# Early GpSimd gathers started in the step-placing stage and spread over both matrix stages, with bins and scaled nodes made elsewhere

**Trace summary.** How to read it: one execution, slowest core, us unless ns; L and a number is a source line. 1 busy time by engine, 2 the same in 40 slices (tenths; PEclk the granted TensorE clock), 3 DMA queues, 4 the chain that set the end, 5 groups by cost and what they waited for, 6 DMA issues and landing times. The chain is left out here.

```text
span 9575.4 us, 238056 instructions
## 1 busy us (share of the span) xinstructions
PE 7694.8 (80%) x57908; PEld 6931.7 (72%) x57909; DVE 6697.5 (70%) x21652; ACT 2774.4 (29%) x9024; POOL 5308.3 (55%) x5451
## 2 busy tenths in 40 slices
PE   0058888888477777777758879999996999999998
PEld 0047777777366666666647779999994999999997
DVE  5368888888688888888879933333334777777776
ACT  0035555555233333333312200000001333333332
POOL 3667777777277777777736500000003777777775
PEclk7589999999699999999979989999996999999999
DMA  3222222222277777778734367777772555555554
GB/s 108 88 69 58 57 58 58 57 58 59 59 243 244 243 243 239 242 244 245 240 99 118 105 235 293 292 294 295 293 271 73 127 126 125 125 125 124 125 125 95
DMA packets 1260623, 1526.40 MB, mean 159 GB/s; under 512 B 655927, under 2 KB 877545, under 8 KB 1259659
## 3 DMA queue, kind: packets, MB, share of 16 engines
q1 hardware_dynamic: 1011581, 1170.82, 37.3%
q0 software_dynamic: 189072, 284.89, 14.1%
q10 hardware_dynamic: 59904, 69.89, 2.1%
HBM read 1087.74 MB, written 437.13 MB: 159 GB/s over the span
## 5 line engine op out<-in xcount | busy, mean ns | idle before, releaser
L988 POOL DMA_INDIRECT l3rows<-table,l3idx x1664 | 1599.5, 961 | 2419.6 <-ACT l3columns L971 1854.5
L1747 POOL DMA_INDIRECT node_rows<-table,l1idx x1664 | 1617.4, 972 | 723.5 <-issue 505.9
L988 POOL DMA_INDIRECT l0rows<-x,l0idx x1456 | 1451.0, 997 | 486.5 <-issue 438.9
L1683 PE MATMUL psum<-l1place_rows,l1lane_rows 128*128 128x196 f32 x6656 | 1513.6, 375 | 0.1
L1593 DVE TENSOR_SCALAR l1lane_rows<-iota,l1columns 128x128 f32<-128x128 f32 x3328 | 1203.4, 362 | 193.7 <-PE psum L1683 188.6
L1683 PEld LDWEIGHTS psum<-l1place_rows,l1lane_rows 128*128 128x128 f32 x6656 | 1152.5, 206 | 99.2 <-issue 24.9
L1594 DVE TENSOR_SCALAR l1place_rows<-l1codes,l1columns 128x196 f32<-128x196 f32 x3328 | 1075.5, 323 | 0.0
L1728 ACT COPY acc<-psum 128x392 f32 x1664 | 716.3, 492 | 1069.0 <-PE psum L1683 933.8
L944 DVE TENSOR_TENSOR acc<-acc,psum 128x128 f32 (+1 forms) x3328 | 842.6, 253 | 229.7 <-PE psum L2118 5.4
L1681 PE MATMUL psum<-l1zeros 128*128 128x1 bf16 x1664 | 289.7, 174 | 605.8 <-DVE l1place_rows L1594 324.7
L2139 ACT ACTIVATE l3relu<-psum,b_edge 128x512 f32<-128x512 f32 x416 | 285.9, 687 | 1529.3 <-PE psum L2083 1529.3
(11 more groups left out here) (394 smaller groups left out, 16172.0 us busy)
## 6 DMA issues: line engine op xcount, KB each, us to landing
dr_adj<-d_adj SPq DMA_DIRECT2D x147, 3136.0 KB
d_adj<-acc SPq DMA_DIRECT2D x832, 392.0 KB
d_rows<-node_rows ACTq DMA_DIRECT2D x416, 164.0 KB
l1s_rows<-d_rows SPq DMA_DIRECT2D x416, 164.0 KB
l0dist<-d_ew SPq DMA_DIRECT2D x416, 128.0 KB
l1dst_all<-d_dst SPq DMA_DIRECT2D x104, 512.0 KB
l3dst_all<-d_dst SPq DMA_DIRECT2D x416, 128.0 KB
l3pre<-ea SPq DMA_DIRECT2D x1664, 32.0 KB
```

The costliest lines, as they stand in the source:

```text
L988: nc.gpsimd.indirect_dma_start(g[:, q, k, 0:cols], None, table, bass.IndirectOffsetOnAxis(ap=idx[:, q, k:k + 1], axis=0)).then_inc(gathere ...
L1683: last = nc.tensor.matmul(m.psum[:, bass.ds(up_to(at[2 + k], 5 * 512 + WCOLS), WCOLS)], lane[:, e, k, :], spot[:, e, k, :], start=False, s ...
L1747: nc.gpsimd.indirect_dma_start(rows[:, q, k, 0:D + 2], None, m.table1, bass.IndirectOffsetOnAxis(ap=idx[:, h, at:at + 1], axis=0)).then_in ...
```

**Starting point.**

- time, median of 3 runs: 9572.59 us (9567.66 to 9579.31)
- time of the profiled execution: 9577.19 us
- its span: 9575.4 us
- mean granted TensorE clock: 0.934
- busy: PE, VectorE, ScalarE, GpSimd: 7694.8, 6697.5, 2774.4, 5308.3 us

**Task.**

```python
def L0(nodes, distance, edges_padding, ...):            # distance = edge_weight
    bins = linspace(0.0, 1.0, 33)
    indicator = heaviside((bins[:-1] - d) * (d - bins[1:]), 0.0)
    mlp = relu(relu(d @ mlp_w1 + mlp_b1) @ mlp_w2 + mlp_b2)
    # both divided by their sums per receiver, then times edges_padding
    edge_pds = power(abs(a * nodes[receivers] - (1.0 - a) * nodes[senders]), b)
    gathered = segment_sum(weights * edge_pds, receivers)
    return relu(nodes @ gamma_self_w + gathered @ gamma_gathered_w + gamma_gathered_b)
x = _layernorm(x + L0(x, edge_weight, edge_weight_n2, ...))
# L1 (attention), L2 (three rounds of weighted sums), L3 (edge network) follow in the same way
```

**Patch.**

- The buffers of the early rows (16 trips) and of all their indices live outside the stages. The indices are written once, by ScalarE in `place_steps`, when all columns of the source steps have been copied; the source field is now the first to be turned and copied.
- GpSimd gathers 3 trips (12 gathers) in `place_steps`, 13 trips (52) in `flat_weights`, and in `place_windows` 12 trips (48) ahead of the edge tiles and 24 (96) behind them: the last 16 of these trips go into the first buffer again once its rows are stored.
- `flat_weights` stores no early rows. `place_windows` stores them in four transfers of 16, 20, 12 and 4 trips.
- The bins are made by VectorE at the end of its work in `place_windows`.
- `layer0_nodes_before` is gone: its loads, memsets and the scaling of the nodes run at the head of `layer0_edges`, where TensorE waits for the scaled nodes and ScalarE for the weights.

```diff
-EARLY_FIRST = 20
+EARLY_STEPS = 3
+EARLY_FIRST = 16
+EARLY_NEXT = TRIPS - EARLY_FIRST
...
+def bin_edges(nc, m, v, s_v, scaled, whole, flag, whole_i):
+    link = Chain(v, s_v)
+    nc.vector.memset(m.binS[:, STEPS:], 0.0)
+    link(nc.vector.tensor_scalar(scaled, m.ewS[:, 0:STEPS], float(BINS), 2.0 * BINS, ALU.mult, ALU.min))
+    link(nc.vector.tensor_scalar(scaled, scaled, -2.0 * BINS, None, ALU.max))
+    link(nc.vector.tensor_copy(whole_i, scaled))
+    link(nc.vector.tensor_copy(whole, whole_i))
+    link(nc.vector.tensor_tensor(flag, whole, scaled, ALU.is_gt))
+    link(nc.vector.tensor_tensor(whole, whole, flag, ALU.subtract))
+    link(nc.vector.tensor_tensor(flag, whole, scaled, ALU.is_equal))
+    link(nc.vector.scalar_tensor_tensor(flag, whole, 1.0, flag, ALU.add, ALU.mult))
+    link(nc.vector.tensor_tensor(m.binS[:, 0:STEPS], whole, flag, ALU.subtract))
...
 def flat_weights(nc, m):            # gpsimd
-            pool.wait_ge(s_idx, 1)
-            nc.gpsimd.nop(nofuse=True)
-            gather_early(nc, m, early, idx, range(EARLY_FIRST), s_early)
+            gather_early(nc, m, m.early, 0, range(EARLY_STEPS, EARLY_FIRST), m.s_early)
...
                                     # sync
-            store_early(nc, m, sp, early, 0, EARLY_FIRST, s_early, s_early_out)
             sp.wait_ge(s_out, 16)
-            sp.wait_ge(s_early_out, 16)
...
 def place_windows(nc, m):           # vector, at its end
+            v.wait_ge(s_fc, WCHUNKS)
+            flat = g[:, :, :].rearrange("p j f -> p (j f)")
+            bin_edges(nc, m, v, s_bins, begins_all[:, :], junk[:, :], flat[:, 0:STEPS], whole_i[:, :])
...
                                     # gpsimd
-            FIRST = 9
-            pool.wait_ge(s_idx, 1)
-            nc.gpsimd.nop(nofuse=True)
-            gather_early(nc, m, early, idx, range(FIRST), s_early)
+            FIRST = EARLY_FIRST + 12
+            gather_early(nc, m, early, EARLY_FIRST, range(EARLY_FIRST, FIRST), s_early)
             pool.wait_ge(s_tile, 1)
...
-            gather_early(nc, m, early, idx, range(FIRST, TRIPS - EARLY_FIRST), s_early)
+            gather_early(nc, m, early, EARLY_FIRST, range(FIRST, EARLY_NEXT), s_early)
+            pool.wait_ge(s_first_out, 16)
+            nc.gpsimd.nop(nofuse=True)
+            gather_early(nc, m, m.early, EARLY_NEXT, range(EARLY_NEXT, MOST), s_most)
+            gather_early(nc, m, m.early, EARLY_NEXT, range(MOST, TRIPS), s_last)
...
                                     # sync, behind the load of `before`
+            store_early(nc, m, sp, m.early, 0, 0, EARLY_FIRST, m.s_early, s_first_out)
...
-            store_early(nc, m, sp, early, EARLY_FIRST, TRIPS, s_early, s_early_out)
+            store_early(nc, m, sp, early, EARLY_FIRST, EARLY_FIRST, EARLY_NEXT, s_early, s_early_out)
+            store_early(nc, m, sp, m.early, EARLY_NEXT, EARLY_NEXT, MOST, s_most, s_early_out)
+            store_early(nc, m, sp, m.early, EARLY_NEXT, MOST, TRIPS, s_last, s_early_out)
...
 def place_steps(nc, m):
-        FIELDS = ((0, m.dstS), (1, m.srcS), (2, m.ewS), (3, m.ew2S))
+        FIELDS = ((1, m.srcS), (0, m.dstS), (2, m.ewS), (3, m.ew2S))
...
+        @block.scalar
+        def _(act):
+            act.wait_ge(s_free, len(FIELDS) * (CHUNKS - 1) + 1)
+            nc.scalar.copy(m.early_idx[:, :, :],
+                           m.srcS[:, 0:STEPS].rearrange("p (t s) -> p t s", s=ITER)[:, :, ITER - UNIT:]
+                           ).then_inc(s_idx, 1)
...
+            pool.wait_ge(s_idx, 1)
+            nc.gpsimd.nop(nofuse=True)
+            gather_early(nc, m, m.early, 0, range(EARLY_STEPS), m.s_early)
...
 def layer0_edges(nc, m):            # vector, ahead of its trips
+            nc.vector.memset(m.wcat[:, :], 0.0)
+            nc.vector.memset(node_view(m.xb)[:, :, D:], 0.0)
+            nc.vector.memset(m.tiny[:, :], TINY)
+            nc.vector.memset(m.w2b[:, BINS:], 0.0)
             nc.vector.memset(hid[D:D + 1, :, :], 1.0).then_inc(s_one, 1)
...
             nc.vector.memset(m.acc[:, :], 0.0).then_inc(s_add, 1)
+            link = Chain(v, s_v)
+            v.wait_ge(s_in, 16 * 9)
+            link(nc.vector.tensor_scalar(m.a[:, :], raw[:, 0:1], 0.0, 1.0, ALU.max, ALU.min))
+            link(nc.vector.scalar_tensor_tensor(m.b[:, :], raw[:, 1:2], -1.0, raw[:, 1:2], ALU.mult, ALU.max))
+            link(nc.vector.tensor_scalar(m.low[:, :], m.b[:, :], 0.0, -1.0, ALU.is_equal, ALU.mult))
+            link(nc.vector.tensor_scalar(m.na[:, :], m.a[:, :], 1.0, None, ALU.subtract))
+            v.wait_ge(s_x, 16)
+            nc.vector.tensor_scalar(node_view(m.xb)[:, :, 0:D], node_view(m.xs, D), m.a[:, 0:1], None,
+                                    ALU.mult).then_inc(s_nodes, 1)
             run_trips(nc.vector, trip_body)
...
             pe.wait_ge(s_one, 1)
+            pe.wait_ge(s_nodes, 1)
...
             stage_first(nc, m, act, idx, col, fields, s_sum, s_staged)
+            act.wait_ge(s_in, 16 * 9)
...
+            sp.dma_start(node_view(m.xs, D), m.x.rearrange("(b p) d -> p b d", p=P)).then_inc(s_x, 16)
+            sp.dma_start(m.w1[:, :], m.L0_gnn_mlp_w1.rearrange("o d -> d o")).then_inc(s_in, 16)
...                                  # and eight more loads of weights, each with s_in
             with nc.sync.Fori(0, TRIPS) as trip:
...
-def layer0_nodes_before(nc, m):
...
-        layer0_nodes_before(nc, m)
         layer0_edges(nc, m)
```

More of the change, by code:

```diff
@@ L190, in _, with gather_early, store_early @@
             nc.tensor.transpose(ps[0:CHUNKS, 0:P], extra[:, :], m.ident[:, :]).then_inc(s_t, 1)
[L193 to L205, removed]
+def gather_early(nc, m, rows, first, trips, sem):
     for t in trips:
         for k in range(UNIT):
-            nc.gpsimd.indirect_dma_start(rows[:, t, k * D:(k + 1) * D], None, m.x,
-                                         bass.IndirectOffsetOnAxis(ap=idx[:, t, k:k + 1], axis=0)).then_inc(sem, 16)
-def store_early(nc, m, sp, rows, lo, hi, s_rows, s_out):
+            nc.gpsimd.indirect_dma_start(rows[:, t - first, k * D:(k + 1) * D], None, m.x,
+                                         bass.IndirectOffsetOnAxis(ap=m.early_idx[:, t, k:k + 1], axis=0)
+                                         ).then_inc(sem, 16)
+def store_early(nc, m, sp, rows, first, lo, hi, s_rows, s_out):
     sp.wait_ge(s_rows, 16 * UNIT * (hi - lo))
-    sp.dma_start(m.d_early[lo * P:hi * P, :].rearrange("(t p) w -> p t w", p=P), rows[:, :, :]).then_inc(s_out, 16)
+    sp.dma_start(m.d_early[lo * P:hi * P, :].rearrange("(t p) w -> p t w", p=P),
+                 rows[:, lo - first:hi - first, :]).then_inc(s_out, 16)
+def bin_edges(nc, m, v, s_v, scaled, whole, flag, whole_i):
[10 more added lines that the diff above has]
+    link(nc.vector.tensor_tensor(m.binS[:, 0:STEPS], whole, flag, ALU.subtract))
 def flat_weights(nc, m):
@@ L233, in flat_weights @@
                                        "carry_column", "exp_argument", "exp", "table", "table_out"))
-        early, idx = early_rows(nc, m, ctx, "fw_", 0, EARLY_FIRST)
-        s_idx, s_early, s_early_out = (m.sem("fw_" + n) for n in ("early_idx", "early_rows", "early_out"))
         run = lambda off: m.dst_flat[off:off + STEPS * P].rearrange("(p s) -> p s", p=P)
@@ L293, in _ @@
         def _(pool):
-            pool.wait_ge(s_idx, 1)
-            nc.gpsimd.nop(nofuse=True)
-            gather_early(nc, m, early, idx, range(EARLY_FIRST), s_early)
+            gather_early(nc, m, m.early, 0, range(EARLY_STEPS, EARLY_FIRST), m.s_early)
         @block.scalar
         def _(act):
-            early_idx(nc, m, idx, 0, EARLY_FIRST).then_inc(s_idx, 1)
             act.wait_ge(s_arg, 1)
@@ L371, in place_windows @@
                                        "fields_copied", "tables_out"))
-        early, idx = early_rows(nc, m, ctx, "pw_", EARLY_FIRST, TRIPS)
-        s_idx, s_early, s_early_out = (m.sem("pw_" + n) for n in ("early_idx", "early_rows", "early_out"))
+        early = sb("early_rows", [P, EARLY_NEXT - EARLY_FIRST, UNIT * D])
+        whole_i = sb("whole_bins", [P, STEPS], i32)
+        s_first_out, s_early, s_most, s_last, s_early_out, s_bins = (
+            m.sem("pw_" + n) for n in ("first_rows_out", "early_rows", "most_rows", "last_rows", "early_out", "bins"))
+        MOST = TRIPS - 4
         edges_in = [m.sem(f"pw_edges_in{a}") for a in range(WCHUNKS // 2)]
@@ L486, in _ @@
         def _(act):
-            early_idx(nc, m, idx, EARLY_FIRST, TRIPS).then_inc(s_idx, 1)
             for j in range(WCHUNKS):
@@ L532, in _ @@
             sp.dma_start(m.d_acttab.rearrange("(r u) -> r u", r=WROWS), whole(act_tab)).then_inc(s_q, 16)
-            store_early(nc, m, sp, early, EARLY_FIRST, TRIPS, s_early, s_early_out)
+            store_early(nc, m, sp, early, EARLY_FIRST, EARLY_FIRST, EARLY_NEXT, s_early, s_early_out)
+            store_early(nc, m, sp, m.early, EARLY_NEXT, EARLY_NEXT, MOST, s_most, s_early_out)
```

(44 more changed lines are left out.)

**Predicted.** GpSimd's gathers, last in both matrix stages, then layer 0's head up to TensorE's start were taken as the path; -41 + 12 - 10 - 22 + 11.5, about -49 us, gave 9524 us, between 9509 and 9545.

**Outcome.** Run time stayed within half a per cent, down by 0.3%.

The changed kernel takes 9539.42 us (median of 9 runs, 9536.54 to 9547.39) against 9572.59 us of the kernel before beside it (9 runs): a ratio of 0.997, with a 95% interval of 0.996 to 0.9979. It is faster by 33 us, a third of a percent.

A forecast was written before the change was run, and what follows sets the result against it.

The forecast's parts named there:

- The bound of the two matrix stages: In flat_weights and place_windows GpSimd's gathers and their rows' store come last; with 52 gathers left, place_windows starts 41 us earlier.
- The twelve gathers in `place_steps`: In place_steps, the 12 gathers moved there hide behind that stage's stores.
- What place_windows costs more: In place_windows, 16 more gathers cost 20 us, idle time returns about 15, slowed gathers and late tile numbers add 7: plus 12.
- The last store: At the end of place_windows, the last store holds 4 trips, not 32: minus 10 us.
- The block ahead of layer 0: Between place_windows and layer 0, the block from 526.0 to 547.5 goes: minus 22 us.
- These four terms: Ahead of layer 0: earlier place_windows -41, its added cost +12, smaller last store -10, removed block -22 us.
- plus 11.5: At layer 0's head, loads and scaling make TensorE begin about 20 us into the block, not 8.6: 11.5 us more.
- nothing later changes: After TensorE's start in layer 0, no further time is gained or lost.
- The way to end slower: In place_windows, 96 gathers behind the edge tiles average 2 us, not 1.25: plus 72 us, near 9596; slower had chance 0.02.

The follow-up runs named there:

- the first pair: The kernel before and the changed kernel, run beside each other for the main result: 9572.59 and 9539.42 us.
- a second pair of traces: The kernel before and the whole change, both unaltered, run once more beside each other: 9577.39 and 9549.14 us, ratio 0.9972.

**Why the prediction was right in direction and too large in size.**

The main cause of the measured outcome: the first gather of layer 0 comes 55.9 us earlier, and layer 0 is paced by GpSimd's stream of 1,456 gathers, which never waits. That stream got 21.5 us longer, 1914.9 us for 1893.4. The rest, 34.7 us, is what layer 0 ends earlier in the two traces; the medians differ by 33 us, 9539.4 for 9572.6. 9524 us had been forecast, between 9509 and 9545.

**The bound of the two matrix stages** was read rightly. The gathers and the stores of their rows came last in both; with the store of the early rows out of `flat_weights` the next stage began 39.7 us earlier (41 had been forecast). The twelve gathers in `place_steps` did hide: `flat_weights` issued its first load at 152.8 us for 152.7.

**What place_windows costs more** had been put at 12 us and measured 14.0: from its start to the end of the last gather it took 225.55 us for 211.53. The tile numbers came 66.6 us into the stage where they came 63.5 us in, and beside the bins seven gathers took 1.62 to 2.32 us, not 0.94, 5.8 us more in sum. These two, 8.9 us, had been put at 7. **The last store**, forecast at 10 us less, gave 8.2: from the end of the last gather to the next block 10.2 us for 18.5.

**The block ahead of layer 0** gave its 22 us: from its first load, or in the changed kernel from that of layer 0, to the first gather it is 2.5 us for 24.6, 22.1 us less. (The forecast's 22 us from 526.0 to 547.5 are 21.5; 547.5 is the end of the scaling of the nodes, and the next block begins at 548.0.) These four terms had been forecast at -61 us, and measured -39.7 + 14.0 - 8.2 - 22.1, which is -55.9 but for rounding.

**The step that failed** is the next one: that TensorE begins 20 us into the block of layer 0 and not 8.6, "plus 11.5", and that "nothing later changes". The start of TensorE was forecast rightly (20.3 us for 8.6 into its block, so 44.2 us earlier in all), but it isn't on the path. The forecast took the head of layer 0, the work ahead of its first trip, for the place where its end is decided. The view of the gathers by tile already showed otherwise in the kernel before: 1,456 gathers with nothing but 0.30 us between any two. With GpSimd made to wait 17 us longer for its first gather, and TensorE's start as in the change, the kernel gained 35 us where the kernel before took 9609 us; the whole change gained 54 us where it took 9605. With the bins and the scaled nodes moved alone, and the gathers as before, TensorE began only 5 us earlier, the first gather 17 us, and the gain was 18 us. Charging 11.5 us too much and leaving out a stream 21.5 us longer partly cancel: -49 was forecast and -33 measured. That the time came to lie in the forecast range is in part this luck.

**What makes the stream longer**: a gather takes 0.94 us, or about 1.35 us where VectorE's burst of one-hots begins 0.45 us after it. The timeline of the changed kernel, GpSimd and then VectorE:

```profile
1209.97 1.35 POOL L1011 DMA_INDIRECT l0rows<-x,l0idx  x1 [0.30 <-issue]
1211.62 0.94 POOL L1011 DMA_INDIRECT l0rows<-x,l0idx  x1 [0.31 <-issue]
1212.87 0.94 POOL L1011 DMA_INDIRECT l0rows<-x,l0idx  x1 [0.30 <-issue]
1214.12 1.35 POOL L1011 DMA_INDIRECT l0rows<-x,l0idx  x1 [0.30 <-issue]
```

```profile
1210.42 0.67 DVE L1150 TENSOR_SCALAR l0onehot<-iota,l0columns 128x128 f32<-128x128 f32 x3
...
1214.58 0.67 DVE L1150 TENSOR_SCALAR l0onehot<-iota,l0columns 128x128 f32<-128x128 f32 x3
```

VectorE works in units of four steps. A unit that waits for nothing takes 4.15 us, and that is three gathers and one delay (3 x 1.25 + 0.41): the two engines fall into step and a third of the gathers meets a burst, until VectorE runs out of rows and waits. In the two traces of the first pair the gathers of 1.2 us or more went from 143 to 220, and the time above 0.945 us a gather summed to 75.0 and 96.4 us, which accounts for the 21.5 us. The earlier sum holds 5.2 us that are the very first gather's alone (6.16 us; 0.94 in the changed kernel), so the delays of the others grew by 26.6 us. In a second pair of traces the sums were 82.8 and 108.0 us. That VectorE can hold GpSimd up is what the Trainium skill states ("SBUF — State Buffer", section "Who interferes with whom"): the two share a pair of ports, `tensor_scalar` can take it in a two-port mode, and the one that comes second is held up wholly. The trace agrees in the hold-up, as the delayed gather ends 0.2 us behind the burst, at 1211.32 against 1211.09; but by the rows the gather had begun first and was the one to be delayed. That the part of it that needs the ports lies later in it would fit, and was not traced.

**What was not forecast, and is open**: the loss isn't constant. Where the kernel before took 9573 and 9577 us the change gained 33 and 28 us; where it took 9605 us the change gained 54 us, close to the whole 55.9. The changed kernel itself scattered less (9539, 9549, 9551 us). Where the kernel before took 9605 to 9609 us the two halves of the change also add up: 37 us for the spread gathers, 18 for the bins and nodes, 54 together. This fits a stream of about 1930 us in the kernel before at those times. It can be estimated: in all eleven traces, whatever the kernel before took beside them, 112.2 to 112.5 us lie between the last gather and the last instruction of the layer norm, and 6993.5 to 7005.5 us between that and its like at the end. With a first gather at 550.6 and 13.5 us of tail, as traced, a time of 9609 us (a span of 9607) leaves 1925 to 1937 us for the stream. Nine traces of altered kernels had 1915 to 1933 us. But the kernel before was not traced at such a time.

Why the kernel before finds its short stream of 1893 to 1901 us at some times, and the changed one doesn't, was not settled. In the kernel before the third, sixth and ninth gather of a trip (of 28) are slowed in 25 trips and the twelfth in one, while with bins and nodes moved the twelfth goes with them in 24 to 36. That is not the whole: with the gathers alone spread the twelfth was slowed in 4 and 17 trips and the stream was still 1919.6 and 1928.6 us. A stall of 0.12 us in VectorE's loop goes together with the old block ahead of layer 0, not with the length of the stream, and three instructions more ahead of that loop brought back neither the stall nor the short stream.

**The way to end slower** that had been named, 96 gathers at 2 us each, did not occur: seven were slowed beside the bins.

**What to carry to other kernels.**

Ask of every loop which engine's row shows no wait from its first instruction to its last: that engine's first instruction is what a change ahead of the loop has to move, and another engine's later start costs nothing as long as it catches up. Price such a stream by its whole length, since here 77 more slowed gathers of 1,456, some 0.4 us each, took back 21.5 of 55.9 us. Where two engines delay each other they can fall into step, so that making one's work smaller moves the delays instead of removing them, and a gain that hangs on such a pattern should be measured at more than one time.

**What the runs showed of the hardware.**

- Making three of four one-hots beside the gathers narrower cut the gather slowed by them from 1.35 to 1.14 us, but the stream stayed at 1925.7 us: VectorE's unit shrank from 4.15 to 3.95 us and kept in step, and 115 gathers still took 1.2 to 1.41 us.
- Instructions of VectorE with two inputs in SBUF slow a gather as well: beside the steps of the bins that have two (1.89 us each) five gathers took 1.62 to 2.32 us. Two beside the steps with one input (1.03 us each) took 1.72 and 1.82. Beside the reciprocal in `flat_weights` (10.55 us, one input) it took 0.94.
- The first gather of layer 0 took 6.16 us in all kernels with the old head, where it begins with the memset of the accumulator (5.29 us), and 0.94 to 1.02 us in those with the new head, although the same memset runs beside gathers there too. That was not explained.
- The kernel before had medians of 9572.6, 9577.4, 9604.9 and 9608.9 us at four times, the changed one 9539.4, 9549.1 and 9551.2 beside the first three.
